# A two-layer transformer on one core: output item in the ring of transposed score banks, no repeated score matmuls, low expert weights split behind the barrier

### Which function is being tuned?

```python
def _L0_attn_ref(x, mask, Wq, Wk, Wv, Wout):
    q = (x @ Wq).reshape(n, s, H, DH)
    k = (x @ Wk).reshape(n, s, H, DH)
    v = (x @ Wv).reshape(n, s, H, DH)
    attn = jnp.einsum('nqhd,nkhd->nqkh', q, k) * scale
    attn = jax.nn.softmax(attn, axis=-2)
    z = jnp.einsum('nqkh,nkhd->nqhd', attn, v).reshape(n, s, d)
    return x + jnp.einsum('nqd,de->nqe', z, Wout)
...
# L0 ffn: top 2 of 10 experts (8 real, 2 null), each a 256 x 256 product with a bias
# L1 attn: as above, but one head of k and v shared by all 16 heads of q, no Wout
# L1 ffn: real(ifft(fft(x) @ w_sparse)) + bias
x = x + _layernorm(_L0_attn_ref(_layernorm(x, axis=-1), ...), axis=-1)
x = x + _layernorm(_L0_ffn_ref(_layernorm(x, axis=-1), ...), axis=-1)
x = x + _layernorm(_L1_attn_ref(_layernorm(x, axis=-1), ...), axis=-1)
x = x + _layernorm(_L1_ffn_ref(_layernorm(x, axis=-1), ...), axis=-1)
```

### What does the change do?

The output item is taken out of the ring of unit slots and gets a place of its own (place 12) in the ring of the three transposed-score banks, which thereby has 33 places in a half; in the last two halves it has a bank of its own. It is waited for with two semaphores of its own. VectorE divides it, as before, behind the units of step 2. The repeated score matmuls are gone. The two subtractions that split the expert weights move from the part ahead of the barrier to the start of VectorE's loop behind it. For the first pair of token tiles ScalarE normalises x ahead of its wait for the transposed gate weights.

```diff
@@ -542,6 +542,7 @@
     shared = layer == 1
     S_BANK, ST_BANK, ST_BANKS, PV_BANK = 0, 4, 3, 7
     P_SLOTS = 4
+    OUT_STEP, OUT_PLACE = 2, 12
     UNITS = HG * QT
     SIDE = UNITS // 2
     MAX_LOADS = 16 * 2 * PARTS
@@ -554,6 +555,7 @@
         v_ready = sem("v_ready")
         item_full, item_done = sem("item_full"), sem("item_done")
         max_loaded = [sem(f"max_loaded{i}") for i in range(2)]
+        out_full, out_done = sem("out_full"), sem("out_done")
         st_full, exp_done, pv_done = sem("st_full"), sem("exp_done"), sem("pv_done")
         zt_ready = sem("zt_ready")
         dve_steps = sem("dve_steps_att")
@@ -601,12 +603,16 @@
             act.activation(dst, m.psum[:, FOLD_BANK, :].rearrange("p (c n) -> p c n", c=KC), ACT.Copy,
                            scale=scale).then_inc(scaled, 1)
 
-        SPREAD = (S_BANK + 3, ST_BANK + 1, ST_BANK + 2, ST_BANK)
+        SPREAD = (S_BANK + 3, ST_BANK + 2, ST_BANK, ST_BANK + 1)
 
         def st_ring(r, i):
 
             late = (r - (HALVES - 2)) * KT * HG + i - KT * HG // 2 if r >= HALVES - 2 else -1
-            return (SPREAD[late % 4], 4) if late >= 0 else (ST_BANK + i % ST_BANKS, ST_BANKS)
+            return (SPREAD[late % 4], 4) if late >= 0 else (ST_BANK + (i + (i >= OUT_PLACE)) % ST_BANKS, ST_BANKS)
+
+        def out_bank(r):
+
+            return {HALVES - 1: S_BANK, HALVES: S_BANK + 2}.get(r, ST_BANK + OUT_PLACE % ST_BANKS)
 
         def items(n):
 
@@ -616,8 +622,6 @@
                 half = n + 1 if second else n + 2
                 if 0 <= half < HALVES:
                     out += [(s, "unit", SIDE * side + QT * second + s % QT) for side in range(2)]
-                if s == 2 and 0 <= n - 1 < HALVES:
-                    out.append((s, "out", None))
             return out
 
         FIRST, LAST = -2, HALVES
@@ -656,9 +660,6 @@
             base = start_of(J, r)
             shape = items(r)
             return [(s, kind, unit, base + i, (starts[r] + i) % 2) for i, (s, kind, unit) in enumerate(shape)]
-
-        def out_at(r):
-            return [i for i, it in enumerate(items(r)) if it[1] == "out"][0]
 
         block = ctx.enter_context(nc.Block())
 
@@ -739,7 +740,7 @@
                 c, stage = FRONT_AT[n]
                 if stage == 0:
                     done = GROUPS // B * 2 * (c // 2) + 2 * (GROUPS // B) - 1 + c % 2
-                    pool.wait_ge(item_done, starts[done] + out_at(done) + 1)
+                    pool.wait_ge(out_done, done)
                 nxt["gpsimd"](pool, "front", c, stage)
             nxt["gpsimd"](pool, "early")
 
@@ -761,14 +762,16 @@
                 if kh == 1:
                     ins.then_inc(item_full, 1)
 
-            def out_item(J, r, index, slot, half_r):
-
-                ge(pe, item_done, index - 1)
-                pe.wait_ge(zt_ready, PER * J + r)
+            def out_item(J, r):
+
+                n = PER * J + r
+                if not isinstance(J, int) or r < HALVES - 1:
+                    pe.wait_ge(exp_done, n * (KT * HG) + OUT_PLACE - ST_BANKS + 1)
+                pe.wait_ge(zt_ready, n)
                 for t in range(QT):
-                    ins = pe.transpose(m.psum[:, S_BANK + 2 * slot, t * P:(t + 1) * P],
-                                       zt[half_r % 2][:, t * P:(t + 1) * P], m.ident[:, :])
-                ins.then_inc(item_full, 1)
+                    ins = pe.transpose(m.psum[:, out_bank(r), t * P:(t + 1) * P],
+                                       zt[(r - 1) % 2][:, t * P:(t + 1) * P], m.ident[:, :])
+                ins.then_inc(out_full, 1)
 
             def pv(J, r, s):
 
@@ -793,10 +796,16 @@
 
                     pe.wait_ge(max_loaded[r % 2], MAX_LOADS * (2 * J + r // 2 + 1))
                 bank, depth = st_ring(r, i)
-                last = i - depth if i >= depth or depth > ST_BANKS else {0: -2, 1: -1, 2: -3}[i]
+                place = i + (i >= OUT_PLACE)
+                before = place - ST_BANKS
                 if r == HALVES - 2 and i == KT * HG // 2:
                     pe.wait_ge(item_done, starts[HALVES - 1])
-                ge(pe, exp_done, n * (KT * HG) + last + 1)
+                if depth > ST_BANKS:
+                    pe.wait_ge(exp_done, n * (KT * HG) + i - depth + 1)
+                elif before == OUT_PLACE and r > 0:
+                    pe.wait_ge(out_done, n)
+                else:
+                    ge(pe, exp_done, n * (KT * HG) + before + (before <= OUT_PLACE))
                 rows = slice(h % 2 * ROW_TILE, h % 2 * ROW_TILE + ROWS + PARTS)
                 pe.matmul(m.psum[:, bank, :],
                           m.k_stack[rows, r // 2 % 2, h // 2, s * P:(s + 1) * P],
@@ -807,12 +816,6 @@
                 for _, _, unit, index, slot in units:
                     for kh in range(2):
                         unit_half(J, unit, index, slot, half_r, kh)
-
-            def keep_busy(r, kh):
-
-                rows = slice(ROW_TILE, ROW_TILE + ROWS)
-                pe.matmul(m.psum[:, S_BANK + 1, :], m.q_stack[rows, r % 4, 0, 0:P],
-                          m.k_stack[rows, r // 2 % 2, 0, kh * 512:(kh + 1) * 512], start=True, stop=True)
 
             def period(J, r):
                 on = 0 <= r < HALVES
@@ -830,19 +833,15 @@
                                 unit_half(J, unit, index, slot, half_r, kh)
                             elif kh == 0 and side < len(FOLDS[r, s]):
                                 fold_step(pe, FOLDS[r, s][side])
-                            elif not loads and side == 1:
-                                keep_busy(r, kh)
                             st(J, r, s, 2 * side + kh)
                     if s >= 1 and on:
                         pv(J, r, s - 1)
                     if s == 0 and 0 <= r - 1 < HALVES:
                         pv(J, r - 1, KT - 1)
-                    for _, kind, unit, index, slot in here:
-                        if kind == "out":
-                            out_item(J, r, index, slot, r - 1)
+                    if s == OUT_STEP and r > 0:
+                        out_item(J, r)
                     if not shared and r == HALVES - 1 and s == 4:
-                        assert starts[r] % 2 == 0
-                        pe.wait_ge(item_done, starts[r] + 1)
+                        pe.wait_ge(out_done, r)
                         nxt["tensor"](pe, "turn")
                     if not shared and r == HALVES - 1 and s == 6:
                         nxt["tensor"](pe, "product")
@@ -859,8 +858,8 @@
                 act.wait_ge(pv_done, n * KT)
                 if not (isinstance(J, int) and n - 3 < 0):
 
-                    act.wait_ge(item_done, start_of(J, r, TURNS) - 2 * FULL + out_at(LOOP_FROM) + 1
-                                if not isinstance(J, int) else starts[n - 2] + out_at(n - 2) + 1)
+                    act.wait_ge(item_done, start_of(J, r, TURNS) - 2 * FULL + 2 * OUT_STEP + 3
+                                if not isinstance(J, int) else starts[n - 2] + 2 * OUT_STEP + 3)
                 act.copy(zt[(r - 1) % 2], m.psum[:, PV_BANK, :]).then_inc(zt_ready, 1)
 
             def period(J, r):
@@ -897,6 +896,17 @@
         def _(dve):
             chain = Chain(dve, dve_steps)
 
+            def out(J, r):
+                if r < 1:
+                    return
+                dve.wait_ge(out_full, PER * J + r)
+                sums = m.psum[:, out_bank(r), :].rearrange("p (g w) -> p g w", w=VW)
+                par, qh, g = (r - 1) % 2, (r - 1) % 2, 2 * J + (r - 1) // 2
+                chain.then(dve.reciprocal(inverse[:, par, :], sums[:, :, DH]))
+                dst = m.z[:, bass.ds(g, 1), qh * QT:(qh + 1) * QT, :].rearrange("p o t (h d) -> p (o t h) d", d=DH)
+                inv = inverse[:, par, :].rearrange("p (g o) -> p g o", o=1).to_broadcast([P, UNITS, DH])
+                dve.tensor_tensor(dst, sums[:, :, 0:DH], inv, ALU.mult).then_inc(out_done, 1)
+
             def period(J, r):
                 if not shared and r == HALVES:
                     nxt["vector"](dve, "early")
@@ -913,19 +923,12 @@
                             dve.wait_ge(item_done, index + 1)
                             ge(dve, max_split, n)
                             dve.transpose(turned[:, par, :], m.minus_max[:, par, :]).then_inc(max_turned, 1)
-                    else:
-
-                        sums = banks[:, 0, :].rearrange("p (g w) -> p g w", w=VW)
-                        par = (r - 1) % 2
-                        chain.then(dve.reciprocal(inverse[:, par, :], sums[:, :, DH]))
-                        qh = (r - 1) % 2
-                        g = 2 * J + (r - 1) // 2
-                        dst = m.z[:, bass.ds(g, 1), qh * QT:(qh + 1) * QT, :].rearrange(
-                            "p o t (h d) -> p (o t h) d", d=DH)
-                        inv = inverse[:, par, :].rearrange("p (g o) -> p g o", o=1).to_broadcast([P, UNITS, DH])
-                        dve.tensor_tensor(dst, sums[:, :, 0:DH], inv, ALU.mult).then_inc(item_done, 1)
```

(11 more changed lines are left out.)

### What did one profiled run look like?

How to read it: one execution, slowest core, us unless ns; L and a number is a source line. 1 busy time by engine, 2 the same in 40 slices (tenths; PEclk the granted TensorE clock), 3 DMA queues, 4 the chain that set the end, 5 groups by cost and what they waited for, 6 DMA issues and landing times. The chain is left out here.

```text
span 2009.8 us, 37042 instructions
## 1 busy us (share of the span) xinstructions
PE 1919.6 (96%) x10600; PEld 878.8 (44%) x10600; DVE 1602.7 (80%) x2356; ACT 1282.8 (64%) x2470; POOL 408.0 (20%) x781
## 2 busy tenths in 40 slices
PE   7989999999999999899999898999999999999997
PEld 4533333333333333377777553333333333333344
DVE  5388999999989998167777648989998999989834
ACT  2327777777777777733333232777777777777753
POOL 1100000000000000134443200000354064245413
PEclk9969999999999999989999895999999999999999
DMA  7631111221111121000000053121122111112002
GB/s 269 201 83 35 42 33 34 42 48 34 38 37 34 35 53 32 1 1 1 0 0 0 24 146 74 36 42 33 34 40 50 34 35 40 34 34 51 9 2 84
DMA packets 82938, 93.27 MB, mean 46 GB/s; under 512 B 38960, under 2 KB 51898, under 8 KB 82874
## 3 DMA queue, kind: packets, MB, share of 16 engines
q1 hardware_dynamic: 81920, 91.70, 19.4%
q10 hardware_dynamic: 960, 0.85, 0.1%
HBM read 60.49 MB, written 32.01 MB: 46 GB/s over the span
## 5 line engine op out<-in xcount | busy, mean ns | idle before, releaser
L879 ACT ACTIVATE scratch<-psum 128x512 f32<-128x512 f32 x2048 | 1068.9, 604 | 371.5 <-PE psum L801 370.5
L909 DVE TENSOR_REDUCE minus_max<-psum 128x1 f32<-128x1024 f32 x1024 | 1205.5, 1219 | 118.2 <-PE psum L757 115.1
L801 PE MATMUL psum<-q_stack,k_stack 50*128 50x512 f32 x2048 | 799.1, 465 | 1.3 <-DVE minus_max L909 0.4
L757 PE MATMUL psum<-k_stack,q_stack 48*128 48x512 f32 x2048 | 690.4, 451 | 28.1 <-DVE z_res L926 12.7
L757 PEld LDWEIGHTS psum<-k_stack,q_stack 48*128 48x128 f32 x2048 | 315.5, 191 | 556.5 <-DVE minus_max L909 478.0
L781 PE MATMUL psum<-scratch,v_group 128*32 128x512 f32 x4096 | 547.1, 606 | 6.8 <-ACT scratch L864 1.7
L801 PEld LDWEIGHTS psum<-q_stack,k_stack 50*128 50x128 f32 x2048 | 332.9, 185 | 163.9 <-ACT scratch L879 159.0
L724 POOL TENSOR_TENSOR max_parts<-turned,zeros 128x32 fp32r<-128x32 f32 x64 | 16.1, 252 | 873.7 <-DVE turned L915 873.7
L781 PEld LDWEIGHTS psum<-scratch,v_group 128*32 128x32 f32 x4096 | 82.4, 108 | 142.2 <-issue 73.9
L1324 DVE SCALAR_TENSOR_TENSOR scratch<-psum,v_res,scratch 128x256 f32<-128x256 f32 x256 | 108.9, 477 | 26.0 <-PE psum L1097 10.3
L1095 PE MATMUL psum<-k_stack,x_pieces 128*128 128x512 f32 x256 | 107.4, 419 | 1.8 <-DVE x_pieces L1332 1.8
(11 more groups left out here) (145 smaller groups left out, 1388.9 us busy)
## 6 DMA issues: line engine op xcount, KB each, us to landing
q_stack<-q_parts SPq DMA_DIRECT2D x384, 64.0 KB, 2.1
k_stack<-k_parts SPq DMA_DIRECT2D x192, 128.0 KB, 4.2
q_parts<-scratch SPq DMA_DIRECT2D x16, 1024.0 KB, 4.2
k_parts<-scratch SPq DMA_DIRECT2D x8, 1024.0 KB, 4.4
x_res<-in_x SPq DMA_DIRECT2D x8, 512.0 KB, 6.9
q_stack<-max_parts SPq DMA_DIRECT2D x256, 4.0 KB
out<-x_res SPq DMA_DIRECT2D x8, 512.0 KB, 2.9
expert_w_sb<-in_expert_w SPq DMA_DIRECT2D x2, 1024.0 KB
```

The lines of the kernel that those rows point to most:

```text
L757: ins = pe.matmul(m.psum[:, S_BANK + 2 * slot + kh, :], m.q_stack[rows, half_r % 4, pair, t * P:(t + 1) * P], m.k_stack[rows, half_r // 2 ...
L801: pe.matmul(m.psum[:, bank, :], m.k_stack[rows, r // 2 % 2, h // 2, s * P:(s + 1) * P], m.q_stack[rows, r % 4, h // 2, :], start=True, sto ...
L879: act.activation(probs[s % P_SLOTS][:, h, :], m.psum[:, st_ring(r, i)[0], :], ACT.Exp, scale=SCALE).then_inc(exp_done, 1)
L909: dve.tensor_reduce(m.minus_max[:, par, unit:unit + 1], banks, AX.XY, ALU.max, negate=True).then_inc(item_done, 1)
```

### What were the times without the change?

| | us |
|---|---|
| median of 3 runs | 2013.17 (2012.33 to 2014.37) |
| profiled execution: time, span | 2011.57, 2009.8 |
| PE busy / DVE busy / ACT busy / POOL busy | 1919.6 / 1602.7 / 1282.8 / 408.0 |
| granted PE clock, mean of the span | 0.971 |
| granted PE clock, 815 to 830 us (drain of the first attention) | 1.00 |
| granted PE clock, 1904 to 1944 us (drain of the second attention) | 1.00 |
| granted PE clock, 845 to 870 us (barrier, start of the expert block) | 0.70 |
| VectorE idle before its first work behind the barrier, at 855.16 us | 7.30 |

### Did it help?

About level: a run takes 0.27% less time than it did.

| | before | after |
|---|---|---|
| median of 18 runs, us | 2013.22 (2010.1 to 2018.79) | 2009.57 (2002.94 to 2010.83) |
| ratio, 95% interval | | 0.9973 (0.9965 to 0.9981) |
| span of the profiled execution, us | 2009.8 | 2006.7 |
| mean granted clock of it | 0.971 | 0.968 |

The change makes the kernel faster by 0.27%, or 5.4 us, about half of the 10.0 us that were forecast; on the forecast's base of 2013.17 us the ratio gives 2007.7 us, inside the range of 1997 to 2009 and above the 2003 named as likeliest. The page of the kernel after: span, PE's busy time, and PE's granted clock in 40 slices.

The account below looks back on a forecast made before the run. The prediction took PE's order to set the time in both attentions, each step of about 2.6 us being a closed loop. Gains of 3.6 + 3.5 + 2.4 + 0.5 = 10.0 us gave 2003 us, range 1997 to 2009.

Parts of the forecast that it names:

- The output item only gains an offset: In both attentions, a score matmul still waits for the same z_res; 0.04 to 0.09 us a half, some 60 halves, 3.6 us.
- Eight steps of the drain lose 0.44 us each: Second attention's end: without repeated matmuls the weighted sum follows scores after 0.67 us, not 1.11; eight steps, 3.5 us.
- The split ahead of the barrier holds GpSimd and so ScalarE: First attention's barrier: splits held VectorE 4.46 us and slowed GpSimd, ScalarE's normalisation waited 3.40 us; 2.4 us counted as gain.
- Behind the barrier the splits fit into VectorE's idle time: Behind the first attention's barrier, the moved splits were to fit into 7.30 us in which VectorE idles.
- the moved normalisation gives 0.5 us: Around the first attention's barrier, ScalarE's normalisation moved ahead was to add a gain of 0.5 us.
- The strongest way to the other side: Second attention's last 36 us: PE idles without repeats, clock halves, could cost 18 us, giving 2021 us; slower overall had chance 0.04.

### Why was the prediction right in its direction and too large in its size?

**Main cause.** As long as the clock is the same, the three parts (the output item, the repeats, the splits) gain 4.7, 2.4 and 2.1 us each by itself and 9.0 us together. Forecast were 3.6, 3.5 and 2.9, together 10.0, so the sum came this close partly by luck: one part was taken too small and two too large. But the changed kernel spends 126 us of an execution at the half clock, the kernel before 117, and an execution gets 0.36 us longer for each of these: 3.3 us go back, which leaves 5.7 by this sum; measured were 0.27% or 5.4 us (ratio 0.9973, 0.9965 to 0.9981). The forecast had no term for the clock at the start of the second attention, where the traced execution of the changed kernel was at the half clock for some 11 us more (granted 0.63 over 70 us, 0.71 before). That the time still fell into the range is owed to the range's width.

**Where the half clock comes from.** With the output item alone moved into the ring the kernel took 0.9997 of the time before, although each half was shorter; 127 us were at the half clock. With the same move, but with the score matmuls of half 0 waiting for the exponentials that they waited for before, it took 0.9977, at 117 us. So in this part the cause is shown, as far as one edit of banks and waits shows it: half 0 has no output item, its place in the ring is kept free all the same, and a score matmul waits for the exponential two before it in place of three. That step took 4.50 us at the half clock, where it takes 4.08 without the wait, and the clock rose some steps later. In the whole change the same repair gave 0.9969, which can't be told from 0.9973; 124 us at the half clock remained. With the repair and the repeats put back they were 118, with the repair and the split put back ahead of the barrier 117. So the rest, about 2.5 us, belongs to no part by itself, and what brings it is not settled; it was seen in 6 executions, and in the traced one it lies at the start of the second attention (0.66 over the 70 us) and at the first transposes of the Fourier block.

Point by point:

- *The output item only gains an offset, 0.04 to 0.09 us a half, 3.6 us in all, because a score matmul behind the freed unit waits for the same product.* The mechanism was right: the wait moved from the unit to the score matmul, and the third score matmul comes 1.59 us after the transposes, 1.67 before. The size was too small. A half gained 0.08 us in the first attention and 0.11 in the second (2.21 us in 27 halves, 3.31 in 29), since there every fourth half had been longer before, 21.85 for 21.74 us, and was no more.
- *Eight steps of the drain lose 0.44 us each, 3.5 us.* The two last halves of the second attention lost 2.99 us together, and with the repeats alone left out the kernel took 0.9985 of the time before, 3.0 us (2.4 at equal half clock). The step that was off is 0.44 for all eight: scores to weighted sum fell from 1.11 us to 0.67 in every second step and to 0.85 in the others. The forecast took 0.67 from one step of the first attention's drain; the next step there had 0.85 (825.85 to 826.70).
- *The split ahead of the barrier holds GpSimd and so ScalarE, 2.4 us.* The barrier opened 3.3 us earlier, 0.74 of them from the halves ahead, so 2.6. The Trainium skill says in "SBUF — State Buffer", section "SBUF: two separate sides", that VectorE and GpSimd share a pair of ports under an exclusive lock, which a VectorE instruction with two operands in SBUF holds against a GpSimd instruction that reads SBUF. The trace agrees: two GpSimd operations on 128x2 words took 2.15 and 2.24 us beside the split and 0.19 and 0.20 without it.
- *Behind the barrier the splits fit into VectorE's idle time, and the moved normalisation gives 0.5 us.* They fitted, with 0.89 us to spare. The 0.5 us are not shown: with the moved split and normalisation alone the kernel gained 2.1 us at equal half clock, where the forecast had 2.9 for both terms.
- *The strongest way to the other side: without the repeats the clock is halved over the last 36 us of the second attention, 18 us.* It did not come. Without the repeats the drain ran at the full clock; only the first transposes of the Fourier block ran partly at the half clock in the trace of the whole change (3.05 us for 1.94). That is not the missing repeats' doing by itself: with these alone left out the transposes took 1.94, and with the repeats kept, and only the output item moved and half 0's waits as before, 3.50. By the 0.36 us found here, 36 us more at the half clock would have cost about 13 us, an estimate, and not 18. The risk was seen in the right quantity and looked for in the wrong place: the stretch that lasted longer was the start of the second attention, which the profile before showed at the half clock as well.

### What carries over to other kernels?

A ring place that stays empty in the first round should not cost a wait there: look at what the first pass through a ring waits for, above all where it runs just behind a stretch at the half clock. Before adding up gains of tenths of a microsecond, look at every stretch of the profile before whose granted clock is 0.5 or between the levels, and ask whether the change touches what PE does while the clock is about to rise. And compare parts at equal time at the half clock: here that turned ratios that seemed not to add up (0.9997, 0.9985 and 0.9991 for 0.9973) into 4.7, 2.4 and 2.1 of 9.0 us.

### What did the runs show of the hardware?

- The time at the half clock differs between executions of one kernel: those of the whole change had mean clocks from 0.966 to 0.971, which is some 137 to 116 us at the half clock, and times from 2002.94 to 2010.83 us. The Trainium skill says in "TensorE: Matmul & The Clock Gate", section "What's actually happening", that the gate looks at PE's activity in windows that run freely and do not start with the kernel, so that the point of the rise varies, by 500 ns either way. The runs agree that it varies; the 21 us between these executions are far more than that figure.
- A step that is 0.4 us longer at the half clock (4.50 for 4.08 us) came with some 10 us more at the half clock in the mean (127 for 117), so a short wait can cost far more than itself there.
- With unread 128x128 matmuls between the units PE was busy by its rows for all of 44 us, and the granted clock stayed at 0.50, the level of 1.2 GHz.
- Two instructions of GpSimd on 128x2 words took 2.15 and 2.24 us beside a VectorE subtraction with both operands in SBUF, in place of 0.19 and 0.20, and its two copies of 128x256 words 2.80 us in place of 0.74.
